# First batch's roots on VectorE and ScalarE, its load split in three, the last down product by tokens, and one signal for two products

### What does this kernel compute?

```python
def ln(x): return (x - mean(x)) / sqrt(var(x) + 1e-5)      # over the 128 channels
def attn(x):                                                # 16 heads, one shared score
    latent = x @ W_basis.T                                  # 64 wide
    v = x @ W_v.T + b_v
    att = softmax(causal(latent @ latent.T / sqrt(64)))
    return (att @ v) @ W_o.T + b_o
def tlin(x, w, s): return (x @ w.T) * s                     # w is -1, 0 or 1
def ffn(x):                                                 # hidden width 512
    h = silu(tlin(x, w1, s1)) * tlin(x, w2, s2)
    h = gelu(tlin(h, h1, s3))
    h = gelu(tlin(h, h2, s4))
    return tlin(h, w3, s_down)
x = x + ln(attn(ln(x)))
x = x + ln(ffn(ln(x)))
```

### What does the change do?

1. The first batch's load is three transfers: tiles 0 and 1, and tiles 4 to 7, from SyncE; tiles 2 and 3 from ScalarE's queue.
2. The first batch's reciprocal roots are a reciprocal on VectorE and a square root on ScalarE. GpSimd builds the mask later; TensorE's waiting products ahead of the first transposes are 4, not 7.
3. In the steady groups the W2 product goes ahead of the W1 product, and only the second signals.
4. The last half group's down product has the activations as its stationary side, so its result has tokens on the partitions. It is multiplied by a row of s_down on VectorE; the scaling on ScalarE and the transposes of that half are gone. Centring of the last group moves from VectorE to ScalarE, and the additions of the end are reordered.

```diff
...
+        s_down_row = xn[2][:, 0, :]
...
-            for h in range(HALVES):
-                s = half_tiles[h]
-                sp.dma_start(x_sb[:, s.start:s.stop, :], xr[0, :, s.start:s.stop]).then_inc(x0_loaded[h], 16)
+            sp.dma_start(x_sb[:, 0:OT, :], xr[0, :, 0:OT]).then_inc(x0_loaded[0], 16)
+            sp.dma_start(x_sb[:, GT:NT, :], xr[0, :, GT:NT]).then_inc(x0_loaded[1], 16)
             sp.dma_start(w_basis[:], w_basis_dup_t).then_inc(w_basis_loaded, 16)
...
             move_x(3)
+            sp.dma_start(s_down_row, s_down.rearrange("c o -> o c").to_broadcast([P, C])).then_inc(row_loaded, 16)
             write_y(0, first=True)
...
                 st.then(pool.memset(xn[i][:, :, C - 1:C], 1.0))
-            st.then(pool.memset(ones[:], 1.0))
-            st.then(pool.memset(mask_own[:], 0.0))
-            st.then(pool.affine_select(out=mask_own[:], in_=mask_own[:], compare_op=ALU.is_ge, fill=NEG,
-                                       base=BANK - P, pattern=[[-1, BANK]], channel_multiplier=1))
+            pool.memset(ones[:], 1.0).then_inc(ones_ready, 1)
+            pool.wait_ge(ones_ready, 1)
...
-            rstd1(0, 0, x_cols)
-            rstd1(0, 1, y_cols)
-            pool.wait_ge(ln1_rstd, 2)
             pool.wait_ge(xn_dve_ready, HALVES)
+            st.then(pool.memset(mask_own[:], 0.0))
+            pool.affine_select(out=mask_own[:], in_=mask_own[:], compare_op=ALU.is_ge, fill=NEG,
+                               base=BANK - P, pattern=[[-1, BANK]], channel_multiplier=1).then_inc(mask_ready, 1)
+            pool.wait_ge(mask_ready, 1)
             pool.memset(lat_l1[0][R:R + 1, :].bitcast(F32), -0.5).then_inc(consts_ready, 1)
...
+            act.dma_start(x_sb[:, OT:GT, :], x.rearrange("b (t p) c -> b p t c", p=P)[0, :, OT:GT]).then_inc(
+                x0_between_loaded, 16)
+            def root_first(h, cols):
+                act.wait_ge(ln1_inverse, h + 1)
+                act.activation(ln_rstd[:, cols], ln_rstd[:, cols], ACT.Sqrt).then_inc(ln1_rstd, 1)
             act.activation(neg[:], ident[:], ACT.Copy, scale=-1.0).then_inc(neg_ready, 1)
+            root_first(0, x_cols)
+            normalise(0, range(0, 2), 0)
             act.wait_ge(basis_done, 1)
             act.copy(w_basis_x[:], ps_yt[:, 0, 0:P]).then_inc(basis_ready, 1)
-            normalise(0, range(0, 2), 0)
+            root_first(1, y_cols)
             normalise(0, range(4, 5), 1)
...
-            def scale_last(h):
-                act.wait_ge(y_done, G + h)
-                act.activation(yt[:, half(h)], ps_y[:].rearrange("p t n -> p (t n)")[:, half(h)], ACT.Copy,
+            def scale_last():
+                act.wait_ge(y_done, G)
+                act.activation(yt[:, half(0)], ps_y[:].rearrange("p t n -> p (t n)")[:, half(0)], ACT.Copy,
                                scale=s_down_col[:, 0:1]).then_inc(yt_ready, 1)
...
             act.wait_ge(y_back, 1)
-            scale_last(0)
+            scale_last()
             last_h3(1, 2)
             last_h3(1, 3)
-            scale_last(1)
+            y_last = y_tok[:].rearrange("p b t j -> p (b t j)")
+            def centre_last(h):
+                act.wait_ge(minus_mean_ready, h + 1)
+                for t in range(h * HT, (h + 1) * HT):
+                    y = y_last[:, t * P:(t + 1) * P]
+                    ins = act.activation(y, ps_u[:, 0, t * P:(t + 1) * P] if h == 0 else y, ACT.Identity,
+                                         bias=ln_bias[:, t:t + 1])
+                ins.then_inc(y_ln_ready, 1)
+            centre_last(0)
+            centre_last(1)
...
                 for t in half_tiles[half]:
+                    if b == 0 and t == OT:
+                        v.wait_ge(x0_between_loaded, 16)
                     ins = v.bn_stats(bn[:, t, :], x_sb[:, b * NT + t, :])
...
+            def invert_first(h, cols):
+                v.wait_ge(ln1_var, h + 1)
+                v.reciprocal(ln_rstd[:, cols], ln_var[:, cols]).then_inc(ln1_inverse, 1)
...
                     t, k, width = max_chunks[n]
+                    if b == 0 and n == 0:
+                        v.wait_ge(mask_ready, 1)
                     v.wait_ge(max_scores_done, NMX * b + n + 1)
...
-            def gate_h1(g, c):
+            def gate_h1(g, c, u_last):
                 v.wait_ge(gate_ready, KC * g + c + 1)
-                v.wait_ge(u_done, KC * g + c + 1)
+                if u_last:
+                    v.wait_ge(u_done, KC * g + c + 1)
                 v.scalar_tensor_tensor(out=h1_full[:, c, :], in0=ps_u[:, c % 2, :],
...
-                gate_h1(g, 0)
-                gate_h1(g, 1)
+                gate_h1(g, 0, first or second)
+                gate_h1(g, 1, first or second)
                 if has_3:
                     lo_h2(g - 1, KC - 1)
                 lo_h1(g, 0)
-                gate_h1(g, 2)
+                gate_h1(g, 2, first or second)
                 lo_h1(g, 1)
-                gate_h1(g, 3)
+                gate_h1(g, 3, first or second)
                 if not has_3:
...
             ln1_variance(0, ins, x_cols)
+            invert_first(0, x_cols)
             ins = ln1_stats(0, 1, x0_loaded[1])
+            ln1_scale(0, 0, x_cols)
             ln1_variance(0, ins, y_cols)
-            ln1_scale(0, 0, x_cols)
+            invert_first(1, y_cols)
             normalise_first(0, range(2, 4))
...
-            def last_variance(h):
+            y_last = y_tok[:].rearrange("p b t j -> p (b t j)")
+            def last_stats(h):
                 v.wait_ge(y_back, h + 2)
                 for t in range(h * HT, (h + 1) * HT):
-                    ins = v.bn_stats(bn[:, t, :], ps_u[:, h, (t - h * HT) * P:(t - h * HT + 1) * P])
-                both_variance(G + 2 + h, ins, slice(h * HT, (h + 1) * HT))
-            y_last = y_tok[:].rearrange("p b t j -> p (b t j)")
-            def add_ln(g):
+                    ins = v.bn_stats(bn[:, t, :], ps_u[:, 0, t * P:(t + 1) * P] if h == 0 else
+                                     y_last[:, t * P:(t + 1) * P])
+                return ins
+            def last_variance(h, ins):
+                cols = slice(h * HT, (h + 1) * HT)
+                both_variance(G + 2 + h, ins, cols)
+                v.tensor_scalar(ln_bias[:, cols], ln_mean[:, cols], -1.0, None, ALU.mult).then_inc(minus_mean_ready, 1)
+            def scale_tokens():
+                v.wait_ge(row_loaded, 16)
+                v.wait_ge(y_back, HALVES + 1)
+                y_two = y_last[:, half(1)].rearrange("p (t c) -> p t c", c=C)
+                st.then(v.tensor_tensor(y_two, ps_g[:, :, 0:P],
+                                        s_down_row.unsqueeze(1).to_broadcast([P, HT, C]), ALU.mult))
+            def add_ln(g, tiles):
                 v.wait_ge(y_ln_ready, g + 1)
-                xs = x_sb[:, g * GT:(g + 1) * GT, :]
-                v.tensor_tensor(xs, xs, y_ln[:], ALU.add).then_inc(out_ready, 1)
-            def centre_last(h):
-                for t in range(h * HT, (h + 1) * HT):
-                    ins = v.tensor_scalar(y_last[:, t * P:(t + 1) * P], ps_u[:, h, (t - h * HT) * P:(t - h * HT + 1) * P],
-                                          ln_mean[:, t:t + 1], None, ALU.subtract)
-                ins.then_inc(y_ln_ready, 1)
+                xs = x_sb[:, g * GT + tiles.start:g * GT + tiles.stop, :]
+                return v.tensor_tensor(xs, xs, y_ln[:, tiles], ALU.add)
...
             lo_last_h3(0, 3)
-            add_ln(G - 3)
+            add_ln(G - 3, slice(0, GT)).then_inc(out_ready, 1)
             lo_last_h3(1, 0)
...
             lo_last_h3(1, 1)
-            last_variance(0)
+            ins = last_stats(0)
             lo_last_h3(1, 2)
+            last_variance(0, ins)
             lo_last_h3(1, 3)
-            centre_last(0)
-            add_ln(G - 2)
+            add_ln(G - 2, slice(0, HT))
+            scale_tokens()
+            last_variance(1, last_stats(1))
+            add_ln(G - 2, slice(HT, GT)).then_inc(out_ready, 1)
             add_last(0)
-            last_variance(1)
-            centre_last(1)
             add_last(1)
...
-            keep_clock(7)
+            keep_clock(4)
+            pe.wait_ge(ones_ready, 1)
             pe.wait_ge(xn_dve_ready, 1)
...
                     pe.wait_ge(xt2_ready, g + 1)
-                if c == 3 or c == 2 and not three:
+                if c >= 2:
                     pe.wait_ge(gated, KC * g + c - 1)
+                if three:
+                    product(ps_u[:, c % 2, :], [(W2, columns(c))], xt_hi, xt_lo, general)
                 product(g_bank(c, three), [(W1, columns(c))], xt_hi, xt_lo, general).then_inc(g_done, 1)
-                if c == 2 and three:
-                    pe.wait_ge(gated, KC * g + 1)
-                product(ps_u[:, c % 2, :], [(W2, columns(c))], xt_hi, xt_lo, general).then_inc(u_done, 1)
+                if not three:
+                    product(ps_u[:, c % 2, :], [(W2, columns(c))], xt_hi, xt_lo, general).then_inc(u_done, 1)
...
```

(41 more changed lines are left out.)

### What did one profiled run look like?

How to read it: one execution, slowest core, us unless ns; L and a number is a source line. 1 busy time by engine, 2 the same in 40 slices (tenths; PEclk the granted TensorE clock), 3 DMA queues, 4 the chain that set the end, 5 groups by cost and what they waited for, 6 DMA issues and landing times.

```text
span 505.3 us, 7637 instructions
## 1 busy us (share of the span) xinstructions
PE 491.4 (97%) x2220; PEld 382.4 (76%) x2220; DVE 419.7 (83%) x1228; ACT 412.7 (82%) x730; POOL 143.2 (28%) x160
## 2 busy tenths in 40 slices
PE   7899999999999999999999999999999999999994
PEld 6567666766766678888888888888888888888893
DVE  6789999999977579769789797797897987976966
ACT  4878678678656698989989889899898898998973
POOL 5354274374373102001231222212312312121121
PEclk9899999999999999999999999999999999999997
DMA  5840000000000000120220211302302112022012
GB/s 169 277 133 1 2 0 2 1 2 1 2 0 1 1 2 21 41 65 21 84 90 34 83 55 60 93 21 83 103 22 83 63 62 83 30 74 63 21 42 65
DMA packets 37354, 25.95 MB, mean 51 GB/s; under 512 B 1825, under 2 KB 32466, under 8 KB 37330
## 3 DMA queue, kind: packets, MB, share of 16 engines
q1 hardware_dynamic: 37330, 25.66, 16.1%
HBM read 14.36 MB, written 11.27 MB: 51 GB/s over the span
## 4 chain that ended last, share of the span: by engine, by line
PE 89%; DVE 4%; ACT 3%; issue 1%; POOL 1%; DMA 1%; POOLq 0%; DVEq 0%; ACTq 0%
PE ps_h L1534 44%; PE ps_yt L1326 12%; PE ps_y L1534 5%; PE ps_u L1534 5%; PE ps_g L1534 4%; PE ps_max L1283 3%; PE ps_s L1308 3%; PE ps_s L1310 3%; PE ps_prep L1258 3%; PE ps_prep L1339 2%; PE ps_prep L1253 1%; PE ps_t L1534 1%; PE ps_max L1339 1%; DVE h_full L1006 1%; DMA x_sb<-x_dram 1%
## 5 line engine op out<-in xcount | busy, mean ns | idle before, releaser
L1534 PE MATMUL ps_h<-h_hi,w_hi 128*128 128x512 f32 (+1 forms) x520 | 198.3, 384 | 0.0
L1534 PE MATMUL ps_h<-h_lo,w_hi 128*128 128x512 f32 (+1 forms) x520 | 197.9, 383 | 0.0
L1534 PEld LDWEIGHTS ps_h<-h_hi,w_hi 128*128 128x128 f32 x520 | 97.7, 188 | 19.5
L1534 PEld LDWEIGHTS ps_h<-h_lo,w_hi 128*128 128x128 f32 x520 | 97.8, 188 | 19.3
L455 POOL TENSOR_TENSOR ln_rstd<-ln_var,minus_half 128x8 f32<-128x8 f32 (+2 forms) x20 | 28.2, 1409 | 179.8 <-DVE ln_var L282 179.8
L1326 PE MATMUL ps_yt<-probs,xa 128*128 128x512 f32 (+1 forms) x192 | 76.0, 500 | 0.0
L1006 DVE SCALAR_TENSOR_TENSOR h_full<-ps_u,scales,gate 128x512 f32<-128x512 f32 x64 | 46.4, 746 | 34.9 <-ACT gate L679 34.9
L553 ACT ACTIVATE probs<-ps_s 128x512 f32<-128x512 f32 (+1 forms) x96 | 45.2, 492 | 22.6 <-PE ps_s L1310 22.0
L690 ACT ACTIVATE h_full<-ps_h,scales 128x512 f32<-128x512 f32 x64 | 44.2, 690 | 22.1 <-PE ps_h L1534 11.0
L1017 DVE TENSOR_TENSOR h_lo<-h_full,h_hi 128x512 fp32r<-128x512 f32 x64 | 46.1, 737 | 16.8 <-ACT h_hi L695 16.7
L504 POOL TENSOR_TENSOR x_sb<-x_sb,y_ln 128x512 f32 (+1 forms) x13 | 33.6, 2586 | 79.9 <-DVE y_ln L1036 79.9
(11 more groups left out here) (146 smaller groups left out, 937.5 us busy)
## 6 DMA issues: line engine op xcount, KB each, us to landing
out_dram<-x_sb SPq DMA_DIRECT2D x15, 256.0 KB, 2.3
x_sb<-x_dram SPq DMA_DIRECT2D x7, 512.0 KB, 3.7
y_rows<-y_blocks SPq DMA_DIRECT2D x14, 256.0 KB, 2.0
y_tok<-y_rows SPq DMA_DIRECT2D x14, 256.0 KB, 2.8
x_rows<-x_blocks SPq DMA_DIRECT2D x13, 256.0 KB, 2.0
xt_raw<-x_rows SPq DMA_DIRECT2D x13, 256.0 KB, 3.1
w_raw<-w_mlp_t_dram SPq DMA_DIRECT2D x1, 2816.0 KB, 12.4
x_sb<-x_dram SPq DMA_DIRECT2D x2, 256.0 KB, 3.0
```

What stands on the lines that cost most here:

```text
L1534: ins = pe.matmul(bank, w[:, chunk, cols], h[:, k, :], start=(k == 0 and n == 0), stop=(k == len(weights) - 1 and n == len(passes) - 1))
```

### How long did it take before?

| | |
|---|---|
| median of 3 runs | 505.8 us |
| the profiled execution | 507.06 us |
| its span | 505.3 us |
| granted TensorE clock, mean | 0.991 |
| TensorE matmul busy | 491.4 us (97%) |
| VectorE busy | 419.7 us (83%) |
| ScalarE busy | 412.7 us (82%) |
| GpSimd busy | 143.2 us (28%) |
| TensorE's share of the chain that ended last | 89% |

### What was expected?

The prediction took TensorE to bound the middle, worth nothing, and a chain to bound the head: 505.8 - 0.2 (head) - 0.3 (tail) = 505.3 us, range 503.4 to 506.8 us.

### Faster or slower?

Run time went up by 1.4%.

The changed kernel takes 512.4 us (median of 5 runs, 511.8 to 513.3) where the kernel before takes 505.8 us: 1.0136 times as long, 95% interval 1.0112 to 1.0160. The prediction was 505.3 us with a range of 503.4 to 506.8 us. The forecast was "no change"; the kernel is 1.4% slower. The granted clock is 0.991 in both profiled runs, so the clock does not make the difference.

The account below looks back on a forecast made before the run.

Parts of the forecast that it names:

- The step that failed: Middle of the kernel: a chunk's gate starts about one product later, hidden by the down product between second and third chunk; worth nothing.
- TensorE has no idle time: Middle of the kernel: TensorE's products follow one another with no idle time, so TensorE bounds it; no time change forecast.
- The other side: Later gate starves TensorE by some 0.4 us in six steady groups, plus 1.28 us table load: about 508.5 us; slower, 0.07.
- The head: Load, statistics, root, normalise and transposes ahead of attention: a chain bounds it, and the change takes off 0.2 us.
- the bias of the second half: Head: new root takes about 0.4 us off, smaller first transfers maybe 0.3; moving the bias gives 0.1 back.
- a second table load: Head: ScalarE's root needs another table than exp's; about 0.4 us of the 1.28 us load may delay attention.
- The tail: End: about 1.05 us leaves, a row multiplication of about 0.45 enters, reordered additions give 0.15 back, stores 0.2; sum -0.3 us.
- the crowding: Tail: the three last stores start within a microsecond or so, not over three, which may cost 0.2 us.
- one signal for two products: Middle of the kernel: drops one wait of VectorE when W1 and W2 products swap; taken as worth nothing.

### Why was the prediction wrong?

**The cause.** The steady groups of the feed-forward part lost the time. In each of them TensorE now does the W2 product ahead of the W1 product in all four pairs. The third W1 product comes late by that, and with it silu on ScalarE and all that ScalarE does behind it, up to the gelu results that free TensorE's banks. A group takes 20.56 us where it took 20.11; 14 groups give 6.3 us of the measured 6.6. Taking the order back alone brought the changed kernel to 506.0 us, even with the kernel before at 506.0 us on the same chip; the order alone, put into the kernel before, made 511.7 us; turning only the third of the four pairs made 512.3 us. Turning only the fourth made 507.6 us, where the kernel before took 505.5 us beside it.

**The step that failed.** The prediction said that the gate of a chunk could start about one product later, that the down product between the second and third pair would hide this, and that it was worth nothing. The down product can only hide a delay of the pairs ahead of it, the first two, and no delay of these reached silu: silu of the first chunk stands behind a table load on ScalarE and starts 2.2 us into the group in either order (326.02 - 323.81 before, 328.50 - 326.27 after). The third pair stands behind the down product, and nothing hides its delay:

- TensorE needs the bank of the third W2 product at once, and that bank is free only when VectorE has made the first gated result. Before, the third W1 product ran in this time. Moving this wait alone ahead of the W1 product cost 1.1 us of the whole time (507.1 against 506.0).
- The third W1 product comes one product and that wait later, so the third silu starts 0.6 us later in the group (5.00 against 4.39 us). ScalarE idles 0.47 us ahead of it and is busy from there through the fourth silu, the scaling, the table load (1.28 us) and gelu. Two gelu results then free their banks too late, and TensorE waits for them 27 times. With the order kept but 0.38 us taken out of this chain (448 of 512 columns of the scaling left out), these waits fell to 2, a group took 20.27 us, and the kernel took 508.5 us: 1.0063 times the kernel before, where the whole change has 1.0136. So of the 0.45 us in a group 0.29 come from the late chain, and 0.16 stay with the wait for the gate.

**"TensorE has no idle time" was read as slack.** The prediction took the idle time of 0.0 ahead of the matmuls to mean that TensorE alone sets the pace, so that other engines' small delays cost nothing. The row can't say that: it reads 0.0 in the changed kernel too, where the weight loads wait for gelu 27 times and for the gate 14 times. Nor does it say how early a bank came free. Before, the third gelu ended 0.11 us ahead of the weight load that needed its bank, and the first about 0.24 us. TensorE's matmul share was 97% of the span in both profiles, with 1.2% between the spans: a share that can't tell the two kernels apart. The Trainium skill says, under Perfetto Trace Analysis, Identifying the Most-Contended Engine, that the busy share of matmuls is no good measure of how near TensorE is to its limit, and names instead the arithmetic done against the peak and the busy share of the weight loads. The trace agrees for the second: it fell from 76% to 74%, and was 76% again with the order taken back.

**The other side had been named, and mis-sized.** The prediction's strongest way to a slower kernel was that the later gate starves TensorE by 0.4 us in each of "the six steady groups", 508.5 us together with a whole table load. The 0.4 us was near the measured 0.45; the number of groups was wrong. The steady form starts with the third of 16 groups, so there are 14, as the 14 starts of the third W1 product show. With 14 that sentence would have read 505.3 + 14 x 0.4 = 510.9 us without the table load. That is 1.0% above the kernel before and far outside the stated range; at 0.07 the chance of a slower kernel was put too low.

**The head.** The forecast was -0.2 us: about 0.6 us off the bias of the second half, and a second table load that takes 0.4 us of it back. The bias starts 0.56 us earlier (7.66 against 8.22 us) and the first scores 0.39 us earlier. The root on ScalarE needs another table, and the exp table (1.28 us) loads from 15.41 to 16.69, behind ScalarE's last copy. From the first score product to the first exp it took 0.73 to 0.74 us in five traces with the old head and 1.21 to 1.22 us in three with the new one, so this loss, sized at 0.4 us, was 0.47 us. The Trainium skill says, in ScalarE activation tables: per-element evaluation and per-set limits, What a function is on this engine, that two functions in different sets are one table load of 1283 ns apart; the trace agrees, with 1.28 us for each of the two extra loads. What the head gained on the whole can't be read from single traces: the first feed-forward product starts at 166.5 to 168.0 us in the five with the old head, at 166.6 to 167.8 us in the three with the new one.

**The tail.** The forecast was -0.3 us. The computation did get shorter: from the last hidden product to the end of the last addition it took 6.3 to 6.4 us in five traces with the old tail and 5.9 us in three with the new one. The stores of the last 512 KB now leave SyncE closer together (they start at 506.37, 506.89 and 507.64 us; before at 498.80, 499.32 and 502.08), for which the prediction gave 0.2 us back. The time from the last addition's end to the end of the span was 3.25 us before and 3.9 us after, but it was anything from 2.3 to 4.3 us with the old stores and 3.7 to 3.9 us with the new ones, so the cost of the crowding is not shown. With the order taken back, head and tail together came to between -0.3 and +1.5 us (1.0012, 0.9994 to 1.0030). The 0.5 us of gain that the prediction gave them lies just outside this; which of its terms fell short stays open.

### What carries over to other kernels?

Where two engines hand work back and forth, ask of each reordering which product another engine is standing still for, and follow that engine to the next result that frees a bank: here one product ordered later on TensorE idled ScalarE for 0.47 us and came back at two other waits in each group. Read slack as the distance between the end of the releasing instruction and the start of the weight load that needs the bank, at every such place in the loop, and count the repetitions of the loop before calling an effect small. Of an addition like "one signal for two products" expect nothing where the wait that it removes is not the last to end: before, all of VectorE's idle time ahead of the gates (34.9 us) ended with silu, and the loss was the same with both signals kept (1.0127) as with one (1.0138).

### What did the runs show of the hardware?

A wait that the weight loads show is longer than what it costs. With the wait for the gate alone moved, the loads showed 0.3 us of waiting at 14 places, 4.0 us in all, and a group grew by 0.10 us, 1.4 us in 14 groups. In the changed kernel they showed 7.3 + 4.4 = 11.7 us, and 14 groups grew by 6.3 us. A weight load stands 0.23 us ahead of its product, so a part of each wait could pass before the product is due; but three waits of 0.25 to 0.32 us in a group cost 0.45 us, more than what goes beyond 0.23 us in each, so this is not the whole account, and the rest stays open. The matmul behind such a wait shows up as longer (0.50 us, where it is 0.40 without the wait), with no idle time ahead of it.
